# The first stage of an attention layer in a new order, with context values held twice and padded with zeros

### What does this kernel compute?

```python
ln_out = _ln(hidden_states, ln_w, ln_b)                               # 256 rows x 256
q  = _ln(_fp8_linear_pertensor(ln_out, wq, ...).reshape(b, s, g, hpg, d), ...)   # g=8, hpg=2, d=128
k  = _ln(_fp8_linear_pertensor(ln_out, wk, ...).reshape(b, s, g, d), ...)
v  = _fp8_linear_pertensor(ln_out, wv, ...).reshape(b, s, g, d)
core = _gqa(q, k, v)                                                  # softmax(q k^T) v
qx = _ln(_fp8_linear_pertensor(ln_out, wqx, ...), ...)
kx, vx = jnp.split(jnp.einsum('bsi,oi->bso', cond, w_kv_x), 2, axis=-1)   # 64 context rows
xout = _gqa(qx, _ln(kx, ...), vx)
catq = _div_clamp_fp8(jnp.concatenate([core, xout], axis=-1), proj_smooth)
return jnp.einsum('bsi,oi->bso', catq, wproj) * (proj_in_scale * proj_w_scale)
```

### What does the change do?

The transposed rows go to two banks, and the first of the four inputs is scaled and its high part made by ScalarE and VectorE, one half each. The filler products are 11 and 13 instead of 18 and 28. The second half of the values is computed after the first scores; the second half of the keys ahead of the context keys; the third group of queries between the two products of context values. ScalarE's and VectorE's orders follow. The loads of the context value weights wait for the first value weights. The context values are held twice, each copy with zeros in the other half of its partitions, so that the transposed context probabilities are copied whole, once, and multiplied in two products of 128 columns. The late layers' loads wait for the context value products instead of the transposed keys.

```diff
-    vx = sb("vx", [2 * SC, NG])
+    vx = sb("vx", [2 * SC, TT, NG])
-    pxT = sb("pxT", [TT * SC, 2, S])
+    pxT = sb("pxT", [TT * SC, 2, 128])
-    ps_zT = ps[:, 5].rearrange("p (k s) -> p k s", k=KT)
+    ps_zT = [ps[:, b, 0:S] for b in (5, 4)]
...
     def sync(sp):
...
+        context_in(0, w_kx_in)
+        sp.wait_ge(w_v0_in, 16)
+        context_in(1, w_vx_in)
...  (gpsimd)
-        nc.gpsimd.memset(pxT[:], 0.0).then_inc(blocks_zeroed, 1)
         keys_or_values_in(1, 0, w_v0_in)
...
         output_in()
+        nc.gpsimd.memset(vx[:], 0.0).then_inc(blocks_zeroed, 1)
...  (scalar: input_scaled, input_high)
-            for kt in range(KT):
+            for kt in range(KT if i else 1):
...
         def context_values_out(c):
             act.wait_ge(vx_done, c + 1)
-            nc.scalar.activation(vx[:, c * CHUNK:(c + 1) * CHUNK], ps[:, CV_BANKS[c]], ACT.Copy
-                                 ).then_inc(vx_ready, 1)
+            act.wait_ge(blocks_zeroed, 1)
+            for t in range(TT):
+                keys = slice(t * SC, (t + 1) * SC)
+                last = nc.scalar.activation(vx[keys, t, c * CHUNK:(c + 1) * CHUNK], ps[keys, CV_BANKS[c]], ACT.Copy)
+            last.then_inc(vx_ready, 1)
...  (probabilities_out)
-            for t in range(TT):
-                keys, rows = slice(t * SC, (t + 1) * SC), slice(t * 128, (t + 1) * 128)
-                last = nc.scalar.activation(pxT[keys, i % 2, rows], ps_pxT[keys], ACT.Copy)
-            last.then_inc(pT_ready, 1)
+            nc.scalar.activation(pxT[:, i % 2], ps_pxT, ACT.Copy).then_inc(pT_ready, 1)
...  (scalar program)
+        input_high(2)
         input_scaled(3)
-        input_high(2)
         input_high(3)
         keys_normalised(0)
+        first_queries_normalised()
+        values_out(0)
+        context_normalised()
         keys_out(0)
-        values_out(0)
-        first_queries_normalised()
-        context_normalised()
         first_queries_out()
-        values_out(1)
         for n in STEPS:
             if n == -2:
                 exponentials(0)
+                values_out(1)
+                keys_normalised(1)
                 queries_raw(1)
-                keys_normalised(1)
-                for c in range(2):
-                    context_values_out(c)
                 keys_out(1)
+                context_values_out(0)
+            if n == -1:
+                queries_raw(2)
+                context_values_out(1)
...
+        def first_input_scaled():
+            dve.wait_ge(affine_ready, 1)
+            dve.wait_ge(zT_done, 1)
+            kind, kt = KINDS[0], 1
+            nc.vector.tensor_scalar(y_in[:, 0, kt * S:(kt + 1) * S], ps_zT[kt], in_affine[:, kind, kt, 0:1],
+                                    in_affine[:, kind, kt, 1:2], ALU.mult, ALU.add).then_inc(y_half_ready, 1)
+            dve.wait_ge(y_half_ready, 1)
+
+        def first_input_high():
+            dve.wait_ge(xq_ready, 1)
+            kind, kt = KINDS[0], 1
+            tick(nc.vector.tensor_scalar(xs_hi[:, kind, kt, :], xq[:, 0, kt, :], in_scale[:, kind, kt:kt + 1], None,
+                                         ALU.mult))
...  (vector program)
+        first_input_scaled()
         input_rounded(0)
+        first_input_high()
         input_rounded(1)
         input_low(0)
         input_rounded(2)
         input_low(1)
+        key_statistics(0, 0)
         input_low(2)
         input_rounded(3)
-        key_statistics(0)
-        first_query_statistics()
+        key_statistics(0, 1)
+        key_variances(0)
+        first_query_statistics(0)
+        input_low(3)
+        key_shifts(0)
+        first_query_statistics(1)
         query_variances()
-        key_shifts(0)
+        keys_normalised(0)
         context_statistics()
-        keys_normalised(0)
-        input_low(3)
...
-            keep_busy(nc, ps[:, 0], ident, 18)
+            keep_busy(nc, ps[:, 0], ident, 11)
...  (context_keys)
+            pe.wait_ge(y_in_ready, len(KINDS))
...  (values_weighted)
-            nc.tensor.matmul(ps_o[i][:, 1, :], vx[:, cols], pxT[:, s, :], start=True, stop=True).then_inc(pv_done, 1)
+            for t in range(TT):
+                last = nc.tensor.matmul(ps_o[i][:, 1, t * 128:(t + 1) * 128], vx[:, t, cols], pxT[:, s], start=True,
+                                        stop=True)
+            last.then_inc(pv_done, 1)
...  (tensor program)
         rows_transposed()
-        keep_busy(nc, ps[:, 0], ident, 28)
+        keep_busy(nc, ps[:, 0], ident, 13)
         keys(0)
         queries(0)
+        keys(1)
         context_keys()
-        keys(1)
         values(0, 0)
         keys_transposed(0)
+        queries_transposed(0)
         values(1, 0)
-        queries_transposed(0)
         context_keys_transposed()
-        values(0, 1)
-        values(1, 1)
         for n in STEPS:
             if n == -2:
                 scores(0)
+                values(0, 1)
                 queries(1)
-                for c in range(2):
-                    context_values(c)
+                values(1, 1)
                 keys_transposed(1)
+                context_values(0)
+                queries(2)
+                context_values(1)
...
-            if (g := group_at(n, 6)) is not None:
+            if (g := group_at(n, 6)) is not None and n >= 0:
                 queries(g)
```

More of the change, by code:

```diff
@@ L73, in attention_layer0 @@
 def attention_layer0(nc, sem, sb, early_sb, ps, P, work, w_q, xs_parts, x, ctxT, x1, x1_ready, ident, minus_half,
-                     kT_done, q_done, qT_ready):
+                     vx_done, q_done, qT_ready):
     PROJECTED_LATER, CAT_SLOTS = 3, 4
@@ L167, in attention_layer0 @@
     w_q_in = [sem(f"a0_w_q{g}_in") for g in range(G)]
-    (x_var_ready, x_rstd_ready, z_ready, zT_done, affine_ready, y_in_ready, xq_ready, xs_hi_ready,
-     xs_ready) = semaphores("x_var_ready x_rstd_ready z_ready zT_done affine_ready y_in_ready xq_ready xs_hi_ready "
+    (x_var_ready, x_rstd_ready, z_ready, zT_done, affine_ready, y_in_ready, y_half_ready, xq_ready, xs_hi_ready,
+     xs_ready) = semaphores("x_var_ready x_rstd_ready z_ready zT_done affine_ready y_in_ready y_half_ready xq_ready xs_hi_ready "
                             "xs_ready")
-    (k_done, k_var_ready, k_rstd_ready, k_shift_ready, k_norm0_ready, k_norm1_ready, kT0_ready, kT1_ready, v_done,
-     v0_ready, v1_ready) = semaphores("k_done k_var_ready k_rstd_ready k_shift_ready k_norm0_ready k_norm1_ready "
+    (k_done, k_var_ready, k_rstd_ready, k_shift_ready, k_norm0_ready, k_norm1_ready, kT_done, kT0_ready, kT1_ready, v_done,
+     v0_ready, v1_ready) = semaphores("k_done k_var_ready k_rstd_ready k_shift_ready k_norm0_ready k_norm1_ready kT_done "
                                       "kT0_ready kT1_ready v_done v0_ready v1_ready")
-    (kx_done, kx_var_ready, kx_rstd_ready, kx_shift_ready, kx_norm_ready, kxT_done, kxT_ready, vx_done,
+    (kx_done, kx_var_ready, kx_rstd_ready, kx_shift_ready, kx_norm_ready, kxT_done, kxT_ready,
      vx_ready) = semaphores("kx_done kx_var_ready kx_rstd_ready kx_shift_ready kx_norm_ready kxT_done kxT_ready "
-                            "vx_done vx_ready")
+                            "vx_ready")
     (q_raw_ready, q_var_ready, q_rstd_ready, q_shift_ready, q_norm0_ready, q_norm1_ready, qT_done) = semaphores(
@@ L197, in raws_done, with context_in @@
         return TT * g
+    def context_in(which, loaded):
+        for half in range(2):
+            nc.sync.dma_start(w_kvx[:, which, half].rearrange("p t n -> p (t n)"), P["w_kvx"][which, half]
+                              ).then_inc(loaded, 16)
     def sync(sp):
@@ L277, in input_scaled @@
         def input_scaled(i):
-            for kt in range(KT):
-                last = nc.scalar.activation(y_in[:, i, kt * S:(kt + 1) * S], ps_zT[:, kt, :], ACT.Identity,
+            for kt in range(KT if i else 1):
+                if kt:
+                    act.wait_ge(y_half_ready, 1)
+                last = nc.scalar.activation(y_in[:, i, kt * S:(kt + 1) * S], ps_zT[kt], ACT.Identity,
                                             scale=in_affine[:, KINDS[i], kt, 0:1], bias=in_affine[:, KINDS[i], kt, 1:2])
@@ L405, in scalar @@
                 exponentials(0)
+                values_out(1)
+                keys_normalised(1)
                 queries_raw(1)
-                keys_normalised(1)
-                for c in range(2):
-                    context_values_out(c)
                 keys_out(1)
-            if (g := group_at(n, 5)) is not None:
+                context_values_out(0)
+            if n == -1:
+                queries_raw(2)
+                context_values_out(1)
+            if (g := group_at(n, 5)) is not None and n >= 0:
                 queries_raw(g)
@@ L416, in scalar @@
                 exponentials(scored(n))
-            if n == 0:
-                act.wait_ge(blocks_zeroed, 1)
             if n == NH - 1:
@@ L488, in input_low @@
             dve.wait_ge(xs_hi_ready, i + 1)
+            if i == 0:
```

(39 more changed lines are left out.)

### Where does the old version spend its time?

The page is one execution under the profiler, slowest core; times in us unless marked ns, Lnnn a source line. Parts: engine busy times, 40 slices in busy tenths (PEclk is TensorE's granted clock), DMA queues, the critical chain, the costliest instruction groups (busy, mean ns, idle before and its releaser), DMA issues.

```text
span 185.0 us, 3555 instructions; the slowest of 8 cores (184.1 to 185.0 us)
## 1 busy us (share of the span) xinstructions
PE 165.4 (89%) x1108; PEld 144.3 (78%) x1108; DVE 139.7 (76%) x524; ACT 113.5 (61%) x350; POOL 52.4 (28%) x87
## 2 busy tenths in 40 slices
PE   4999966897999999998998989798999999888870
PEld 4999644666999999997997978697999987586660
DVE  2647784786697997999999979586897948578461
ACT  3076418177789998779997999653554654442310
POOL 5900720527383444160707100001040202000500
PEclk9999999999999999999999999999999999999997
DMA  4799999989799911930000000000000000000001
GB/s 99 217 324 314 329 270 181 156 213 300 268 331 289 187 29 60 303 153 0 0 2 4 0 0 2 4 0 0 2 4 0 0 4 2 0 0 0 4 2 57
DMA packets 6343, 18.99 MB, mean 103 GB/s; under 512 B 1772, under 2 KB 3380, under 8 KB 5812
## 3 DMA queue, kind: packets, MB, share of 16 engines
q0 software_dynamic: 2016, 10.75, 22.6%
q1 hardware_dynamic: 4308, 8.01, 14.8%
HBM read 20.59 MB, written 0.26 MB: 113 GB/s over the span
## 4 chain that ended last, share of the span: by engine, by line
PE 55%; DVE 21%; ACT 14%; issue 6%; POOL 2%; DVEq 0%; ACTq 0%; POOLq 0%
PE ps L58 9%; PE ps L1738 7%; PE ps L702 7%; PE ps L1753 4%; ACT a_p L359 4%; PE ps L797 3%; PE ps L824 3%; ACT a_px L361 3%; PE ps L783 2%; PE ps L1789 2%; DVE a_top L603 2%; DVE work L595 2%; PE ps L811 2%; DVE a_q_stats L499 2%; PE ps L834 1%
## 5 line engine op out<-in xcount | busy, mean ns | idle before, releaser
L58 PE MATMUL ps<-ident 128*128 128x128 f32 x164 | 23.0, 301 | 2.6 <-POOL ident L251 2.6
L58 PEld LDWEIGHTS ps<-ident 128*128 128x128 f32 x164 | 22.2, 217 | 3.1 <-POOL ident L251 2.6
L226 POOL TENSOR_TENSOR a_q_rstd<-a_q_var,minus_half 128x8 f32<-128x8 f32 x8 | 13.4, 1681 | 32.5 <-DVE a_q_var L503 32.5
L359 ACT ACTIVATE a_p<-ps,a_top 128x256 f32<-128x256 f32 x32 | 15.2, 474 | 10.6 <-DVE a_top L604 10.5
L797 PE MATMUL ps<-work 128*128 128x256 f32 x64 | 20.0, 394 | 0.0
L824 PE MATMUL ps<-a_pT,work 128*128 128x256 f32 x64 | 17.5, 396 | 1.7 <-ACT a_pxT L370 1.7
L1130 POOL TENSOR_TENSOR late_rstd<-late_mv,minus_half 128x1 f32<-128x1 f32 x6 | 3.5, 586 | 53.1 <-DVE late_mv L1391 53.1
L1738 PE MATMUL ps<-w_q,xs_parts 128*128 128x256 f32 x100 | 17.0, 295 | 0.3 <-issue 0.3
L702 PE MATMUL ps<-w_q,xs_parts 128*128 128x256 f32 x128 | 17.2, 287 | 0.0
L702 PEld LDWEIGHTS ps<-w_q,xs_parts 128*128 128x128 f32 x128 | 15.9, 191 | 0.1
L603 DVE TENSOR_REDUCE a_top<-ps 128x1 f32<-128x256 f32 x32 | 13.4, 419 | 3.1 <-PE ps L798 2.3
(11 more groups left out here) (238 smaller groups left out, 410.9 us busy)
## 6 DMA issues: line engine op xcount, KB each, us to landing
w_q<-in_w_q POOLq DMA_DIRECT2D x8, 512.0 KB, 10.4
late_up<-in_up SPq DMA_DIRECT2D x1, 2304.0 KB, 12.3
w_q<-in_up POOLq DMA_DIRECT2D x1, 2304.0 KB, 12.1
a_w_kv<-in_w_kv POOLq DMA_DIRECT2D x4, 512.0 KB, 15.1
a_w_kvx<-in_w_kvx SPq DMA_DIRECT2D x4, 512.0 KB, 13.9
a_w_out<-in_w_out POOLq DMA_DIRECT2D x1, 2048.0 KB, 30.9
late_down<-in_down SPq DMA_DIRECT2D x1, 1152.0 KB, 15.8
late_w_kv<-in_a_wkv SPq DMA_DIRECT2D x1, 512.0 KB, 13.7
```

The source lines that it names most:

```text
L58: nc.tensor.matmul(bank[:, 0:128], ident[:], ident[:], start=True, stop=True)
L226: nc.gpsimd.tensor_tensor(out, var, minus_half[0:rows, 0:columns], ALU.pow).then_inc(ready, 1)
L359: nc.scalar.activation(p[:, s, t], ps_s[:, t, 0:S], ACT.Exp, bias=top[:, s, t, 0:1], accum_out=total[:, s, t, 0:1])
```

### How long did it take before?

| what | value |
|---|---|
| time, median of 3 runs | 186.67 us (186.61 to 186.7) |
| profiled execution: time, span of its slowest core | 186.71 us, 185.0 us |
| spans of the 8 cores | 184.1 to 185.0 us |
| TensorE (PE), busy share | 89% |
| VectorE (DVE), busy share | 76% |
| ScalarE (ACT), busy share | 61% |
| GpSimd (POOL), busy share | 28% |

### What did the forecast say?

The prediction took TensorE's own order of work, with its serial first stage, to bound the kernel. It summed 186.67 - 5.3 (start) - 2.0 (new order) - 0.2 (heads' stage) = 179.2 us, range 176.3 to 182.6.

### What happened to the run time?

Change in run time: +1.1%.

The changed kernel takes 188.82 us (median of 188.28 to 189.07) against 186.64 us: a ratio of 1.0109, with a 95% interval of 1.0085 to 1.0134. It is slower by 2.2 us, where 179.2 us was forecast. One further execution of it, at 207.72 us, had the cores of one die at a lower clock and is left out.

The account below looks back on a forecast made before the run.

Parts of the forecast that it names:

- case for the other side: First products and second head: full DMA engines hold key and query weights, late context value weights add tenths; 187.2 us, slower 0.03.
- The start of the first products: First stage, before the key products: they begin near 11.2 us in place of 16.49, 5.3 us gained, all on the path.
- fewer fillers ahead of the transposes: TensorE before the transposes: eleven fillers end near 7.0 us where 18 end at 9.79, some 2.6 us gained.
- 6.2 less 3.2 behind them: Transposes to key products: 13 fillers instead of 28, and scaling shared by two engines, bring the inputs to about 3.2 us.
- The new order: First key products to second head's scores: fewer bank hand-overs and products put into waits remove half TensorE's idle time, 2.0 us.
- The heads' stage: Long heads: ScalarE copies context probabilities once, 0.28 us less a head; TensorE about 0.02 more; 0.2 us gained in all.

### Why was the prediction wrong?

**The main cause.** The context value weights, 1 MB in two loads, were issued only when the first value weights had landed, at 18.5 us. By then the second half of the value weights, three groups of query weights and the output weights were already queued, 4.2 MB with about 1 MB of it landed, and four more groups followed at 30.6 us. The load landed at 40.06, 21.5 us after its issue, while the new order wanted it at 34. TensorE stood for 6.15 us, and then ran the first products at half of its full clock, four of them in 3.75 us instead of 1.88. With the loads issued at once and all else kept, the kernel took 181.75 us instead of 188.82; the kernel before with only these loads held back took 188.42 us instead of 186.63. Both directions are measured, so this is shown.

The Trainium skill, "DMA: Bandwidth & Descriptors", section "Issuing engines are not separate DMA queues", says that transfers started by different engines end up on the same 16 DMA engines and interleave. The runs agree: with the 2 MB of output weights, which another engine issues, moved behind, the same late load landed within 11.9 us of its issue instead of 21.5, and nothing waited for it.

**The step that failed.** The prediction put the late context value weights at nothing in its sum. It named them only inside its case for the other side, and priced them at some tenths of a microsecond; they cost 7.1 us. It had seen the DMA side full from 10 us on (its share was 1.05 from 10 to 20 us, 1.11 from 20 to 30 and 0.85 from 30 to 40), but asked only whether full DMA engines would hold the first products. It never set the landing time of the moved load against the time at which the earlier stage would ask for it. An estimate from the windows would have done. From 20 to 40 us the kernel before moved 276 and then 161 GB/s, 218 in the mean; about 3.2 MB still queued at 18.5 us and the 1.05 MB themselves take 19.5 us at that rate, which is 38 us. (In the changed kernel the load's 21.5 us moved 5.3 MB at 245 GB/s, as the four later groups joined it.)

**The start of the first products, forecast 5.3 us and all of it on the path, failed in both parts.** The first key products were to start near 11.2 us. They started at 13.03, against 16.24 before: 3.2 us. GpSimd's new fill of the doubled context values, 1.88 us, held VectorE's rounding of the first input for 1.60 us instead of 0.29. In the kernel without the late load, moving the fill behind the context keys' power brought the start from 13.13 to 11.18 and the time from 181.75 to 180.0 us. That 11.18 meets the forecast is partly luck: the prediction's own steps, 2.6 us from fewer fillers ahead of the transposes and 6.2 less 3.2 behind them, add up to 5.6 and a start at 10.9.

Nor was the start all on the path. Without the late load and with the fillers of before, the key products started at 16.17 and the kernel took 182.49 us; the start at 13.13 gave 0.7 us of it, not clear of noise, and the start at 11.18 gave 2.5 us for 5.0. At 13.13 TensorE had idled 2.0 us before, and ran the key products and the first query products at a lower clock, in 2.50 and 3.23 us instead of 2.12 and 2.08. At 11.18 the weights came next: TensorE waited 0.66 and 1.42 us for them.

**The new order, forecast 2.0 us, was undersized.** With the old fillers and no late load the second head's scores start at 43.6 instead of 47.3 us, and the kernel takes 182.49 us, 4.2 under before. The prediction counted half of the 4.0 us that TensorE idles from 20 to 40 us. Up to the second head's scores it idled 5.2 us from 20 us on before, and 2.3 us in that kernel. How the 4.2 us divide between the order and the rest of the change isn't measured.

**The heads' stage, forecast 0.2 us, brought nothing measurable.** From the second head's scores to the end of the span it is 137.7 us before and 137.6 after, though ScalarE's busy time from 52 to 120 us fell from 59.9 to 56.6 us. The prediction's reading that this copy does not bound the stage held; 0.2 us is too small to confirm here.

**The sum.** From 186.6 us, the order and the single copy take 4.2, fewer fillers 0.7, and the late load gives 7.1 back: 188.8. These are the steps between measured kernels, so they add up by construction. With neither the late load nor the early fill the kernel took 180.0 us, 6.6 under before, where 7.5 was forecast. So the gains that were forecast are there in the main, though not term by term, and the two costs that the sum left out outweighed them.

### What carries over to other kernels?

A load that is put off has a deadline: take its issue time, add all bytes already queued on any DMA queue at the rate that the windows show, and hold that against the time at which the new, earlier order asks for it. Speeding up a stage pulls every deadline in it forward. A wait on TensorE can be paid twice, as the granted clock may fall behind it: 6.15 us of waiting were followed here by products that took 2.9 us longer, though filling the wait moved the median time by only 0.65 us. And a fill on an idle GpSimd isn't free when VectorE is on the path beside it.

### What did the runs show of the hardware?

The GpSimd fill held VectorE until it was done. In four kernels a VectorE operation with its operands in SBUF ended only 0.15 us behind the fill, or less: on the changed kernel's slowest core it took 1.60 us instead of 0.29 (fill ending at 10.70, operation at 10.85), and in the kernel with the load at once 1.97 us (10.80 and 10.95):

```profile
8.98 1.97 DVE L481 TENSOR_SCALAR a_clipped_in<-a_y_in 128x512 f16<-128x512 bf16 x1
```

```profile
8.93 1.87 POOL L265 MEMSET a_vx<- 128x2048 f32 x1
```

On six of the changed kernel's eight cores it took 2.50 us, and its row begins half a microsecond ahead of the fill's row, on core 1 for example at 8.74 us, where the fill's row runs from 9.22 to 11.09. At 0.29 us it would have been done at 9.03, so either VectorE was held before the fill's row begins, or that row begins late; the traces don't say which. In the kernel with late output weights a pair of 2-element operations took 2.74 us instead of 0.17, again from before the fill's row. The Trainium skill, "SBUF — State Buffer", section "SBUF: two separate sides", says that VectorE in a two-port mode and GpSimd share a port pair as an exclusive lock, which the one that starts first holds for a whole instruction while the other blocks. The rows agree that one blocks until the other is done. Which one took the lock first can't be read from them: on those six cores VectorE's row starts first, and VectorE waited all the same. VectorE's operation from PSUM just before wasn't held: it took 0.55 us with the fill beside it for its last 0.3 us (changed kernel, slowest core), and 0.54 us in the kernel with the fill moved away.

TensorE's granted clock was 0.5, which is its 1.2 GHz level, behind the 6.15 us wait. Behind the shorter idle time ahead of the first key products it fell on some cores and not on others: in the changed kernel the first eight key products took 2.11 us at full clock on the slowest core after 1.51 us idle, and on its core 5, after 2.79 us idle, 3.64 us:

```profile
13.22 3.64 PE L732 MATMUL ps<-a_w_kv,xs_parts 128*128 128x512 f32 x8 [2.79 <-DVE xs_parts L513]
```

Five of the eight cores, idle for 2.55 to 2.94 us, took 3.45 to 3.65 us. Core 3 idled 2.19 us and core 2 even 2.98, and both took 2.11. Which core falls isn't settled by these traces.
